# Four graph layers with norms on one core: each engine's step order, the graphs it runs ahead and the PSUM banks placed anew

**Profiler page.** How to read it: one execution, slowest core, us unless ns; L and a number is a source line. 1 busy time by engine, 2 the same in 40 slices (tenths; PEclk the granted TensorE clock), 3 DMA queues, 4 the chain that set the end, 5 groups by cost and what they waited for, 6 DMA issues and landing times.

```text
span 1375.2 us, 23302 instructions
## 1 busy us (share of the span) xinstructions
PE 1213.4 (88%) x8470; PEld 921.8 (67%) x8470; DVE 1081.7 (79%) x2228; ACT 849.9 (62%) x1425; POOL 788.5 (57%) x729
## 2 busy tenths in 40 slices
PE   5678998989999998999999899999989899996864
PEld 4567667667776767777676777777677677765451
DVE  3458797897969789796978979697887969786755
ACT  2353766767566676756567675757667575764624
POOL 5238456593755658385555838565584846556221
PEclk8989999999999999999999999999999999998988
DMA  3100000100100010100001000100010010000000
GB/s 104 46 31 17 29 19 16 32 32 32 32 32 16 16 32 31 31 32 32 16 16 32 31 32 32 32 17 16 32 31 31 32 32 17 16 1 16 1 16 16
DMA packets 30769, 37.05 MB, mean 27 GB/s; under 512 B 4672, under 2 KB 22208, under 8 KB 30656
## 3 DMA queue, kind: packets, MB, share of 16 engines
q1 hardware_dynamic: 30656, 35.56, 8.1%
HBM read 27.17 MB, written 8.39 MB: 26 GB/s over the span
## 4 chain that ended last, share of the span: by engine, by line
PE 43%; DVE 26%; POOL 19%; issue 9%; ACT 1%; DMA 1%; POOLq 0%; DVEq 0%; SPq 0%
PE PS L813 31%; DVE attn L757 7%; POOL mask L380 6%; POOL x L347 6%; PE PS L955 6%; DVE stats L611 4%; POOL rstd L343 4%; PE PS L968 3%; POOL sL L357 2%; DVE el L662 2%; DVE zL L606 2%; PE PS L830 2%; DVE mv L615 1%; DVE x L763 1%; DVE x L640 1%
## 5 line engine op out<-in xcount | busy, mean ns | idle before, releaser
L757 DVE TENSOR_TENSOR attn<-PS,adjF 128x1024 f32<-128x1024 f32 x256 | 301.0, 1217 | 55.1 <-PE PS L955 55.0
L546 ACT ACTIVATE attn<-attn 128x1024 f32<-128x1024 f32 x256 | 267.0, 1054 | 94.4 <-DVE attn L757 88.5
L369 POOL TENSOR_TENSOR mask<-adjH,adjL 128x512 f32<-128x512 f32 x64 | 84.9, 1336 | 204.5 <-PE PS L813 201.9
L391 POOL TENSOR_TENSOR adjF<-adjH,adjL 128x512 f32<-128x512 f32 x64 | 86.7, 1364 | 193.4 <-DVE attn L757 192.1
L347 POOL TENSOR_SCALAR x<-x,nmean,rstd 128x256 f32<-128x256 f32 x256 | 180.8, 716 | 13.4
L343 POOL TENSOR_TENSOR rstd<-veps,mhalf 128x2 f32<-128x2 f32 x128 | 97.5, 762 | 126.2 <-DVE nmean L619 123.1
L968 PE MATMUL PS<-attn,A 128*32 128x512 f32 x1024 | 137.4, 609 | 4.2 <-ACT pvR L552 2.1
L374 POOL TENSOR_SCALAR mask<-mask 128x512 f32<-128x512 f32 x64 | 125.2, 1957 | 5.7
L813 PE MATMUL PS<-adjH,sH 128*128 128x512 f32 x256 | 106.1, 415 | 15.9 <-DVE adjL L606 14.4
L813 PE MATMUL PS<-adjL,sH 128*128 128x512 f32 x256 | 101.6, 397 | 0.0
L813 PE MATMUL PS<-adjH,sL 128*128 128x512 f32 x256 | 101.3, 396 | 0.0
(11 more groups left out here) (153 smaller groups left out, 3868.2 us busy)
## 6 DMA issues: line engine op xcount, KB each, us to landing
adjN<-in_adj SPq DMA_DIRECT2D x16, 1024.0 KB, 5.5
x<-in_x SPq DMA_DIRECT2D x16, 512.0 KB, 3.9
out<-x SPq DMA_DIRECT2D x16, 512.0 KB, 2.9
raw<-in_L_gnn_W SPq DMA_DIRECT2D x4, 256.0 KB, 7.0
raw<-in_L_gnn_W SPq DMA_DIRECT2D x1, 512.0 KB, 4.8
raw<-in_L_gnn_Wp SPq DMA_DIRECT2D x2, 128.0 KB, 5.2
bias<-in_L_gnn_b SPq DMA_DIRECT2D x1, 128.0 KB, 4.5
raw<-in_L_gnn_C SPq DMA_DIRECT2D x8, 4.0 KB, 1.7
```

The lines of the kernel that those rows point to most:

```text
L391: pool.tensor_tensor(adjF[:, m, :], f32(adjH[p][:, m, :]), f32(adjL[p][:, m, :]), ALU.add)\
L546: act.activation(a[:], a[:], ACT.Tanh).then_inc(act_S.sem, 1)
L757: dve.tensor_tensor(attn[(2 * i + j) % 4][:], PS[:, first:first + 2, :], adjF[:, m:m + 1, :].broadcast_to([P, 2, N]), ALU.mult).then_inc(d ...
```

**Old kernel.**

- median of 3 runs: 1377.04 us (1375.72 to 1379.56)
- the profiled execution: 1376.97 us, span 1375.2 us
- busy, share of the span: PE 1213.4 us (88%), DVE 1081.7 (79%), ACT 849.9 (62%), POOL 788.5 (57%)
- weight loads on TensorE (beside the matmuls): 921.8 us (67%)
- chain that ended last: PE 43%, DVE 26%, POOL 19%, issue 9%
- mean granted TensorE clock: 0.967 of full speed

**Task.**

```python
def L0(x, adj, W1, b1, W2, b2, W3, b3):            # three GCN layers
    x = relu(adj @ (x @ W1) + b1)
    x = relu(adj @ (x @ W2) + b2)
    return adj @ (x @ W3) + b3

def L1(h, adj, W, a):                               # attention, softmax over axis 1
    Wh = h @ W
    e = leaky_relu(Wh @ a[:256] + (Wh @ a[256:]).T, 0.2)
    att = softmax(where(adj > 0.5, e, -9e15), axis=1)
    return elu(att @ Wh)

def L2(x, adj, W):                                  # mean of neighbours
    agg = adj @ x / maximum(adj.sum(-1, keepdims=True), 1e-6)
    return relu(concat([x, agg], 2) @ W.T)

def L3(X, A, Wp, bp, C):                            # 8 heads of 32
    Xp = X @ Wp[h] + bp[h]; Xc = Xp @ C[h].T
    return relu(concat over h of tanh(A * (Xc @ Xp.T)) @ Xp)

for layer in (L0, L1, L2, L3):
    x = layernorm(x + layer(x, adj, ...))
```

**Patch.** No operation is added, taken away or resized. The lists of GpSimd, ScalarE, VectorE and TensorE are put in another order, the number of graphs by which each step runs ahead is set anew with them (the lists begin at another point of the turn, too), the store is issued behind the next loads, and the banks and the readers to wait for follow from that. Bank entries that show the pattern are kept below, the others are left out.

```diff
 ORDER = {
     "sync": """
-        0.out 4.LA 4.LX
+        3.LA 3.LX 0.out
     """,
     "gpsimd": """
-        1.n2.1 2.n1.0 2.n1.1 2.mask3 1.af2 1.af3 0.n4.0 3.xs0 3.xs1 2.z0 0.n4.1 2.z1 2.z2 2.z3 1.n3.0 1.n3.1
-        2.pL1 3.xb 2.pL3 3.whole0 3.mask0 3.whole1 3.mask1 3.whole2 3.whole3 3.mask2 2.af0 2.af1 2.n2.0
+        1.af1 2.n1.0 2.n1.1 1.af2 3.xs0 1.af3 2.z0 2.z1 0.n4.0 0.n4.1 3.xs1 2.z2 2.z3 1.n3.0 1.n3.1 2.pL1 2.pL3
+        3.xb 3.whole0 3.whole1 3.whole2 3.mask0 3.mask1 3.whole3 3.mask2 2.af0 2.n2.0 3.mask3 2.n2.1
     """,
     "scalar": """
-        1.Xc1 3.h1.0 1.S1.1 3.r1.1 3.h1.1 2.er0 2.ex0 1.S2.0 1.S2.1 3.s2.0 3.s2.1 1.S3.0 1.S3.1 1.S4.0 2.er1
-        2.ex1 1.S4.1 1.PV0 1.S5.0 1.S5.1 1.S6.0 1.S6.1 2.zT0 1.S7.0 1.S7.1 2.zT1 1.PV1 2.G0 2.G1 4.xs0 4.xs1
-        2.A0 3.wb 3.z0 4.aT0 4.aT1 4.aT2 4.aT3 3.z1 2.A1 3.z2 3.e0 3.p0 3.z3 3.e1 4.g0.0 3.p1 3.e2 4.g0.1 3.e3
-        2.vT0 2.vT1 3.p2 3.wv0 3.p3 3.wv1 2.Xp0 4.r0.0 4.r0.1 4.h0.0 2.Xh0 4.h0.1 2.Xp1 2.Xh1 3.y0 2.Xc0 4.s1.0
-        2.Xn0 2.Xn1 4.s1.1 2.S0.0 2.S0.1 4.deg 3.y1 4.r1.0 2.S1.0
+        3.s1.0 3.s1.1 1.S0.0 2.y1 1.Xn0 1.S0.1 1.Xn1 2.er0 2.ex0 1.S1.0 3.r1.0 1.S1.1 3.h1.0 1.S2.0 3.r1.1
+        3.h1.1 1.S2.1 1.S3.0 2.er1 2.ex1 1.S3.1 3.s2.0 1.S4.0 1.S4.1 1.PV0 3.s2.1 1.S5.0 1.S5.1 1.S6.0 1.S6.1
+        2.zT0 2.zT1 1.S7.0 2.G0 1.S7.1 4.xs0 1.PV1 2.G1 3.wb 3.z0 2.A0 3.z1 3.z2 3.e0 4.xs1 4.aT0 4.aT1 4.aT2
+        4.aT3 3.z3 3.p0 2.A1 3.e1 3.p1 3.e2 4.g0.0 3.e3 3.p2 4.g0.1 2.vT0 2.vT1 3.wv0 3.wv1 3.p3 4.r0.0 4.r0.1
+        4.h0.0 2.Xp0 2.Xh0 2.Xp1 4.h0.1 2.Xh1 3.y0 2.Xc0 2.Xc1 4.deg
     """,
     "vector": """
-        3.m3 4.g0.0 4.g0.1 3.rs 3.pL0 3.rdeg 2.vT0 2.vT1 3.pL2 3.wv0 3.wv1 2.Xl0 4.h0.0 4.h0.1 2.Xl1 3.y0 2.Xc0
-        4.s1.0 2.S0.0 2.S0.1 4.s1.1 2.S1.0 2.S1.1 3.y1 4.h1.0 2.S2.0 2.S2.1 2.Xc1 4.h1.1 3.er0 2.S3.0 2.S3.1
-        3.at0 4.s2.0 4.s2.1 2.S4.0 2.S4.1 3.n2.0 3.er1 2.S5.0 2.S5.1 3.at1 3.n2.1 2.S6.0 2.S6.1 4.a2.0 4.n1.0
-        4.a2.1 2.S7.0 2.S7.1 4.n1.1 3.zT0 3.zT1 2.T0 4.d0 2.T1 3.G0 2.n4.0 3.G1 4.d1 4.dg 2.n4.1 3.u0 3.ag0
-        3.n3.0 4.m0 5.aT0 5.aT1 5.aT2 5.aT3 4.m1 3.u1 3.ag1 3.n3.1 4.m2
+        1.Xl0 3.h0.0 1.Xl1 3.h0.1 2.y0 1.Xc0 1.Xc1 3.s1.0 1.S0.0 3.s1.1 1.S0.1 2.y1 1.S1.0 1.S1.1 2.er0 1.S2.0
+        1.S2.1 2.at0 3.h1.0 3.h1.1 1.S3.0 1.S3.1 2.n2.0 1.S4.0 1.S4.1 2.er1 3.s2.0 1.S5.0 1.S5.1 3.s2.1 2.at1
+        2.n2.1 1.S6.0 1.S6.1 3.a2.0 3.n1.0 3.a2.1 3.n1.1 2.zT0 2.zT1 1.S7.0 1.S7.1 3.d0 3.d1 3.dg 2.G0 1.T0 2.G1
+        1.T1 1.n4.0 1.n4.1 3.m0 2.u0 2.ag0 3.m1 2.n3.0 4.aT0 4.aT1 4.aT2 4.aT3 2.u1 2.ag1 3.m2 2.n3.1 3.m3 3.pL0
+        4.g0.0 3.rdeg 3.rs 4.g0.1 3.pL2 2.vT0 2.vT1 3.wv0 3.wv1
     """,
     "tensor": """
-        4.aT2 4.aT3 2.A1 4.a0.0 4.a0.1 2.vT0 2.vT1 4.w0.0 4.w0.1 2.Xp0 2.Xp1 3.at0 2.Xc0 2.Xn0 4.s1.0 2.Xn1
-        4.s1.1 2.S0 3.at1 2.S1 4.a1.0 2.Xc1 2.PV0 2.S2 4.a1.1 3.hp0 2.PV1 2.S3 4.s2.0 4.s2.1 2.PV2 2.S4 3.hp1
-        2.PV3 2.S5 4.a2.0 2.PV4 2.S6 4.a2.1 2.PV5 2.S7 3.zT0 2.PV6 5.aT0 3.zT1 2.T0 2.PV7 3.G0 2.T1 3.G1 3.A0
-        3.ag0 4.bc 3.ag1 5.aT1
+        2.hp1 1.PV2 1.S4 3.s2.0 1.PV3 1.S5 3.s2.1 1.PV4 1.S6 3.a2.0 3.a2.1 2.zT0 2.zT1 1.PV5 1.S7 1.PV6 2.G0
+        1.T0 2.A0 1.PV7 2.G1 3.bc 1.T1 2.ag0 2.ag1 4.aT0 4.aT1 4.aT2 4.aT3 2.A1 4.a0.0 4.a0.1 2.vT0 2.vT1 4.w0.0
+        4.w0.1 2.Xp0 2.Xp1 3.at0 2.Xc0 2.Xc1 4.s1.0 2.S0 4.s1.1 3.at1 2.Xn0 2.Xn1 2.S1 3.hp0 4.a1.0 2.PV0 2.S2
+        4.a1.1 2.PV1 2.S3
     """,
 }
...
 BANK = {
...
-    "a0.0": (3, (("dve_aT", 3, 0),)),
-    "vT0": (6, (("dve_aT", 1, -2), ("dve_T", 1, 1),)),
-    "vT1": (2, (("dve_u", 1, 0),)),
-    "S0": (3, (("dve_Xc", 0, 0),), (("act_r0", 0, -2), ("act_z", 3, -1), ("dve_S", 15, 1),), (("dve_s1", 0, -2), ("dve_a2", 1, -1), ("dve_er", 1, 0),), (("act_Xp", 1, 0),)),
-    "S7": (1, (("dve_S", 13, 0),)),
-    "zT0": (0, (("dve_S", 11, 1), ("dve_er", 0, 0),)),
-    "zT1": (2, (("dve_S", 15, 1), ("dve_y", 0, 0),)),
-    "bc": (4, (("dve_S", 15, 2), ("act_r0", 0, 0),)),
...
+    "zT0": (6, (("dve_s2", 1, -1), ("dve_er", 0, 0),)),
+    "zT1": (4, (("dve_S", 13, 1), ("dve_er", 1, 0),)),
+    "S7": (0, (("dve_a2", 1, -2), ("dve_S", 11, 0),), (("dve_S", 13, 0),)),
+    "bc": (3, (("dve_S", 15, 2), ("dve_y", 0, 1),)),
+    "a0.0": (2, (("dve_aT", 3, 0),)),
+    "vT0": (5, (("dve_aT", 1, -2), ("dve_G", 0, 0),)),
+    "vT1": (2, (("dve_g0", 0, -2), ("dve_T", 1, 1),)),
+    "S0": (2, (("act_Xp", 1, 0),), (("dve_y", 0, -1), ("dve_S", 15, 1),), (("act_Xp", 0, 0),), (("dve_Xc", 0, 0),)),
...
 }
```

More of the change, by code:

```diff
@@ L53 @@
 BANK = {
-    "aT2": (0, (("dve_zT", 0, 2), ("act_r1", 0, 1),)),
-    "aT3": (3, (("dve_u", 0, 2), ("act_r0", 1, 1),)),
-    "A1": (1, (("dve_G", 1, 0),)),
-    "a0.0": (3, (("dve_aT", 3, 0),)),
-    "a0.1": (1, (("act_A", 1, 2), ("dve_s2", 0, 1),)),
-    "vT0": (6, (("dve_aT", 1, -2), ("dve_T", 1, 1),)),
-    "vT1": (2, (("dve_u", 1, 0),)),
[L61 to L70, removed]
-    "S0": (3, (("dve_Xc", 0, 0),), (("act_r0", 0, -2), ("act_z", 3, -1), ("dve_S", 15, 1),), (("dve_s1", 0, -2), ("dve_a2", 1, -1), ("dve_er", 1, 0),), (("act_Xp", 1, 0),)),
-    "at1": (1, (("act_Xn", 0, 1), ("dve_g0", 1, -1),)),
-    "S1": (2, (("act_Xn", 1, 0),), (("dve_S", 1, 0),)),
@@ L74 @@
-    "a1.0": (0, (("dve_s1", 1, 0),)),
-    "Xc1": (6, (("dve_S", 1, 0),)),
-    "PV0": (7, (("act_PV", 1, 1),)),
[L77 to L89, removed]
-    "S7": (1, (("dve_S", 13, 0),)),
-    "zT0": (0, (("dve_S", 11, 1), ("dve_er", 0, 0),)),
-    "aT0": (5, (("dve_a2", 1, 1),)),
-    "zT1": (2, (("dve_S", 15, 1), ("dve_y", 0, 0),)),
[9 rows of a table removed]
+    "hp1": (4, (("dve_S", 5, 1), ("dve_g0", 1, -1),)),
@@ new lines @@
+    "S4": (0, (("dve_S", 7, 0),)),
+    "s2.0": (5, (("dve_S", 3, 2), ("dve_aT", 1, 0),)),
+    "S5": (0, (("dve_S", 9, 0),)),
+    "s2.1": (6, (("act_r1", 1, 0),)),
+    "PV1": (7, (("act_PV", 0, 0),)),
+    "S6": (1, (("dve_S", 11, 0),), (("dve_er", 1, -1), ("dve_S", 5, 0),)),
+    "a2.0": (5, (("dve_s2", 0, 0),)),
+    "a2.1": (0, (("dve_S", 11, 2), ("dve_s1", 1, 0),)),
+    "zT0": (6, (("dve_s2", 1, -1), ("dve_er", 0, 0),)),
+    "zT1": (4, (("dve_S", 13, 1), ("dve_er", 1, 0),)),
+    "S7": (0, (("dve_a2", 1, -2), ("dve_S", 11, 0),), (("dve_S", 13, 0),)),
@@ new lines @@
+    "G0": (5, (("dve_a2", 0, -1), ("dve_S", 3, 1),)),
+    "T0": (4, (("dve_zT", 1, -1), ("dve_S", 13, 0),)),
+    "A0": (6, (("dve_zT", 0, 0),)),
+    "G1": (1, (("dve_S", 15, 1), ("act_r1", 0, -1),)),
+    "bc": (3, (("dve_S", 15, 2), ("dve_y", 0, 1),)),
[7 rows of a table added]
+    "A1": (4, (("dve_T", 0, 1), ("dve_zT", 1, 0),)),
+    "a0.0": (2, (("dve_aT", 3, 0),)),
+    "a0.1": (4, (("act_A", 1, 2), ("dve_g0", 1, 1),)),
+    "vT0": (5, (("dve_aT", 1, -2), ("dve_G", 0, 0),)),
+    "vT1": (2, (("dve_g0", 0, -2), ("dve_T", 1, 1),)),
@@ L103 @@
+    "w0.0": (0, (("dve_aT", 0, 0),)),
+    "w0.1": (1, (("dve_aT", 2, 0),)),
+    "Xp0": (4, (("dve_g0", 1, -2), ("act_A", 1, 0),)),
+    "Xp1": (2, (("dve_vT", 1, 0),)),
+    "at0": (3, (("act_z", 3, 0),)),
+    "Xc0": (5, (("dve_vT", 0, 0),)),
+    "Xc1": (6, (("dve_u", 1, 0),)),
+    "s1.0": (1, (("act_r0", 1, 0),)),
+    "S0": (2, (("act_Xp", 1, 0),), (("dve_y", 0, -1), ("dve_S", 15, 1),), (("act_Xp", 0, 0),), (("dve_Xc", 0, 0),)),
[10 rows of a table added]
+    "S3": (0, (("act_Xn", 1, 0),), (("dve_S", 5, 0),)),
 }
```

**Forecast.** TensorE, busy 74.80 of 79.98 us per turn, bounded the kernel. About 4 us off GpSimd's chain against n4.0 2 to 3 us later gave 1.5 to 2 us per turn, 24 to 32 us in 16: 1350 us, between 1318 and 1390.

**After the run.** New time over old: 1.0067, so slower.

| | before | after |
|---|---|---|
| median | 1376.17 us (5 runs) | 1386.0 us (5 runs, 1381.32 to 1389.61) |
| ratio after to before | | 1.0067, 95% interval 1.0039 to 1.0095 |
| span of the profiled execution | 1375.2 us | 1387.8 us |
| TensorE, VectorE, GpSimd busy | 1213.4, 1081.7, 788.5 us | 1228.1, 1099.7, 748.7 us |
| mean granted TensorE clock | 0.967 | 0.952 |

A forecast was written before the change was run, and what follows sets the result against it.

The forecast's parts named there:

- wait of 2.7 us ahead of vT: TensorE before the transposes vT: stands 2.7 us per turn until GpSimd has applied n3; the largest single piece of idle time.
- GpSimd's chain to n3: GpSimd from the moments of n4.0 to n3's end, 19.1 us without real gaps: about 4 us leave the stretch to vT.
- the mask of 1.98 us: GpSimd's list: the 1.98 us mask goes elsewhere, named among the work taken out of the chain to n3.
- About 1.5 to 2 us of it remain as a gain: Whole turn: 1.5 to 2 us less per turn, so 24 to 32 us over 16 turns.
- the later moments of n4.0: VectorE: d0, d1, dg and G1 now precede n4.0, put at 2 to 3 us later.
- 5.2 us as all that any order could take away: TensorE, busy 74.80 of 79.98 us per turn: no order takes more than 5.2 us, some 83 us from 16 turns.
- The strongest way to slower: GpSimd: xs0 waits for data loaded only after n1.1, n3 comes 1.5 us later, time near 1400 us; slower 0.25 overall.

**Why the prediction was wrong.**

The forecast was 1350 us, faster, by 1.5 to 2 us per turn; measured were 1386.0 us for 1376.17, slower by 0.7%. **The main cause: the change took away TensorE's wait of 2.7 us ahead of vT and let another one, for VectorE's low parts adjL, grow from 0.6 to 3.8 us per turn, because small instructions of VectorE now stand held behind GpSimd's for 3.4 us ahead of adjL, where it was 0.6 us; behind that longer piece TensorE's clock is at its lower level in every turn and not in about half of them.** The first part cost the gain, the second made the kernel slower. With extra products laid into the wait, so that TensorE is not idle there, the clock stayed at 1.00 and the changed kernel took 1365.6 us; the kernel before with the same remedy took 1368.29 us.

- *The wait of 2.7 us ahead of vT goes, because GpSimd's chain to n3 gets shorter.* It went, but in these turns not for that reason alone. GpSimd's stretch from the moments of n4.0 to the end of n3 did shrink, from 19.1 to 15.6 us (612.87 to 628.45); the forecast took about 4 us out of it (the mask of 1.98 us that it also named stood ahead of the stretch). But the moments of n4.0 also came 3.9 us later, where the forecast had 2 to 3: GpSimd went on with them 10.2 us ahead of the moment at which TensorE was ready for a0.0 before (603.90 and 614.07), 6.2 us after (612.87 and 619.10). So n3 was done 9.0 us behind that moment before and 9.4 us after, and vT no longer waited because a0.0, which goes ahead of it, itself began 3.8 us late. That is partly luck. In the one late turn in which next to nothing was held, n3 was done 6.8 us behind it, and 0.3 us of the wait were left; with adjL moved ahead of n3.0's moments on VectorE, 2.1 us of it came back.
- *About 1.5 to 2 us of it remain as a gain.* This is the step that failed. The sum set the shorter chain on GpSimd against the later moments of n4.0 and had no term for TensorE's other wait in the same stretch, the one for adjL, though VectorE has the moments of n4 and n3 to do ahead of these low parts. From the instruction behind the second gL to the first adjL VectorE took 7.7 us before (604.34 to 612.05) and 10.5 us after (609.78 to 620.28), 2.8 us more. TensorE's own work in the same place became 0.4 us shorter, 9.3 us for 9.7. So the wait grew from 0.6 to 3.8 us, and TensorE's idle time in a turn stayed at 5.3 to 5.4 us in ten of eleven turns, for 5.2 to 5.4 before. With VectorE's four aT moved ahead of n3.0 and nothing else, the wait was 0.6 us again and the kernel took 1339.07 us, 2.5% less than before the change; that takes both n3.0's own work and its held time out of the way.
- *An instruction on VectorE costs what its row says.* It was not said, but the sum rested on it. veps and nmean need 0.17 and 0.15 us when alone. In that stretch they took 1.15, 1.18, 1.31 and 0.39 us after, 3.4 us too much, and one took 0.72 us before, 0.6 us too much; the difference is the 2.8 us by which adjL comes later. Without the held time VectorE takes 7.1 to 7.2 us there in both kernels, so the steps that were moved ahead of adjL did not lengthen its way by their own work. The wait follows the held time: 3.8 us of wait where 3.4 us are held, 2.8 us in the one turn with 2.4, and 0.9 us in the one with 0.4. With GpSimd's n3.0 put ahead of its z2, so that z2 does not run at that moment, nmean fell from 1.31 to 0.16 us, the wait from 3.8 to 2.6 us and the time to 1370.93 us. The Trainium skill, "SBUF — State Buffer", section "Who interferes with whom", says that of VectorE in a two-port mode and GpSimd the one that comes second "fully blocks" for the whole instruction of the other, and names `tensor_scalar` among the forms that can be in that mode; the trace agrees, veps being released at 619.14 us when GpSimd's instruction ended at 619.12, though it does not show the mode.
- *A microsecond of idle time on TensorE costs a microsecond, and its busy time is fixed.* The forecast took 74.80 us of work per turn and 5.2 us as all that any order could take away. It costs more or less by how it is laid. In the 3.8 us wait nothing ran on TensorE, and in the products behind it the granted clock was 0.50, that is 1.2 of 2.4 GHz; the same 529 matmuls of a turn took 73.5 us without such a stretch, 74.8 to 76.1 us with it. The kernel before spread 5.4 us over pieces of 2.7, 1.2, 0.6 us and less, and 5 of 11 turns ran at full clock throughout; in the changed kernel none of 11 did. What makes a wait of this size lower the clock in one turn and not in the next was not settled: with pieces of 2.7 us the kernel before had it in 6 of 11 turns, with pieces of 2.6 and mostly 0.8 us, left by another order on GpSimd, every turn had it, and with pieces of 2.1 and 0.6 us, left by the moved aT, 4 of 12. The Trainium skill, "TensorE: Matmul & The Clock Gate", part 1, has these two levels and says that "the default state is throttled, and activity releases the throttle"; the runs with extra products agree, at a clock of 1.00 in their steady turns.
- *The strongest way to slower was the load of x, which stands in GpSimd's list right ahead of xs0.* The wait came, 3.24 us on GpSimd, but z1 was through at 612.70 us and GpSimd went on with the moments of n4.0 at 612.87, and TensorE did not wait for n3. The time went up as in that rival, but not for its reason. The wait does put z0 and z1 later, and z1 is the instruction behind which the veps of n4.0 was held; what that is worth no run separates.

VectorE's longer busy time in sum, 1 to 2 us per turn, does not set the turn: it was still 68.1 us in a turn of 78.66 us, once extra products kept TensorE's clock up.

**What to carry to other kernels.**

When steps of an engine are reordered, give every wait on its list a term in the sum, the short ones too (0.6 us here), and not only the wait that is to be shortened. Look at how TensorE's idle time is laid and not at its sum alone: the same 5.3 us per turn cost 1 us more with 3.8 us in one piece than with 2.7. Before a small VectorE instruction is put on the critical path, look which GpSimd instruction will be running at that moment, and put the steps that other engines wait for in front of it.

**What the runs showed of the hardware that was not expected.**

Useless work made a kernel faster: 24 products of 128x256 per turn that nobody reads, laid into a wait of 3.8 us, took 1.3% off the changed kernel (1365.6 us, a ratio to before of 0.9937 for 1.0067).

A `tensor_scalar` of GpSimd on 128x256 float32 took 559 ns with add and multiply by nmean and rstd, and 1224 ns with subtract and multiply, where the mean was read out of mv. Which of the two differences does it was not tried.

On VectorE the low parts (high subtracted from whole) that read one input from PSUM never took over 0.70 us in either trace; of those with both inputs in SBUF pL took up to 2.92 us, xTL from hid up to 1.38 us and XpL up to 1.11 us, with 0.68 to 0.69 us in the median. Only the latter ever took longer.
